# A first stretch in an order of its own, and new pauses between merged steps, in a two-layer decoder kernel

## Chip, cores and metric

The kernel runs on one core of a Trainium2 chip. The metric is device time in microseconds (us), median of three executions. TensorE is called PE in the profile, VectorE DVE, ScalarE ACT, GpSimd POOL and SyncE, which issues most DMAs, SP.

## What is computed

Four sequences ("batches" b = 0 to 3) of 1024 tokens and 256 channels go through two layers; the context has 77 tokens of 192 channels. Cut to what matters:

```python
x = x + attn0(layernorm(x))    # 16 heads of 16: causal softmax(q k^T / 4 + alibi) v, then w_proj
x = x + xattn0(layernorm(x))   # softmax((x Wq)(ctx Wk)^T / 8)(ctx Wv) Wo + bo, 16 heads of 64
x = x + ffn0(layernorm(x))     # ternary weights, int8-like activations, silu(gate) * up, inner 1024
x = x + attn1(layernorm(x))    # 16 heads: (q k)^2 with log-sigmoid gates in place of softmax
x = x + xattn1(layernorm(x))   # as xattn0, 8 heads
x = x + ffn1(layernorm(x))     # blockwise fp4 weights and activations, inner 704
return x
```

## The kernel before, in words

**One order for all engines.** `schedule()` writes one list of steps by hand-set costs. Each engine walks the same list and carries out its own part of each step, so each engine's queue, SP's with its DMAs too, has the steps in the order of the list. `merged(*streams)` interleaves streams: each has a total cost and a begin and end between 0 and 1, and the stream whose spent cost divided by `total / (end - begin)` is least gives the next step (`begin` is where its count starts). A step's cost is thus the room that the other streams get behind it; a `pause` step is a cost only and is dropped from the list. A stream whose costs add up to more than its declared total runs on alone when the others are done.

**Attention of layer 0.** A group n is 4 of the 16 heads of a batch; there are 16 groups, four to a batch. `front_steps(0, b)` is layer norm (`stats_a`, `norm_a`), transposes (`xnT`, L820) and eight products `qk` (L841), each followed by `cut`: ACT (L1748) and DVE (L1280) and ACT (L1755) and DVE (L1284) split the product into three bf16 parts and SP stores them in two DMAs; the parts have two buffers, so the ACT of cut q waits for the store of cut q - 2. `load(n)` (SP, L2181 and on) brings a group's queries SQ and keys SK back, for which all eight cuts must have been stored, into one of two buffers, which the exponentials of group n - 2 must have left. `maxima_steps(n)`: 48 products (PE L881), each reduced by DVE (L1343 with the mask, L1347 without), then `max_cut` and `max_rows`, through DRAM into SQ. `exponentials_steps(n)`: per fill a product (L898), a mask (L901), ACT's exponential (L1789) and products with V (`pv`, L915), at the end of a half `out` (ACT copies the sum) and `normalise` (PE transposes it, L820). The maxima of group n + 1 stand beside the exponentials of group n, from 0.25 to 0.85 of them. `values_steps` makes V (L871).

**Beside the attention** stand other streams, phase by phase. Phase 0 (batch 0 of attention) has `fold_steps(0)` and `ternary_steps()`: the fold is eight rounds j for layer 0 (four for layer 1), and a round is two `fold_kv` (L1034), four `fold_A` (L1042) and four `fold_V` (L1052), each result copied by ACT (L1724, L1856, L1860) into one of four buffers and stored by SP (L2228, L2235) as 154 KB, and `fold_load(j + 2)`. Phase 1 has cross attention and feed-forward of batch 0 (`cross_steps`, `ffn0_steps`), then the fold of layer 1; phases 2 to 8 follow in the same way; `cross1` and `ffn1_steps` stand beside the attention of layer 1 (powers instead of exponentials: L968, ACT L1822 and L1827, DVE L1397, POOL L2039, PE L988). After phase 8 the cross attention and feed-forward of the last batch run with nothing beside them.

**The beginning.** SP loads batch 0, constants and weights, then batches 1 to 3 (`load_x`, 1 MB each), and then walks the list. `opening_steps()` is the front of batch 0, `load(0)`, `load(1)`, the maxima of group 0 from 0.3 to 1 beside the values, and the exponentials of group 0 with the maxima of group 1. `schedule()` has the opening chained ahead of the rest of batch 0 as the attention side of phase 0, with 219,100 declared, against 58,000 for fold and ternary steps.

Of the kernel before, what the change touches and what calls it, by code (L numbers as in the profile page):

```python
# [14 lines left out]
BATCH, T, C = 4, 1024, 256  # L15
# [64 lines left out]
FRONT0, FRONT1, VALUES, MAXIMA, EXPS, OUT, POWERS = 18800, 23900, 6800, 10400, 19500, 8000, 22500  # L80
LN_COST, START_COST = 4000, 8000

# [103 lines left out]
def exponentials_steps(n):  # L186
    for half in range(2):
        last = half * TPB + 2
        for i, h in fills_of(half):
            yield ("exp", n, half, i, h), 0  # L190
            if h == (2 if i == last else HG - 1):
                if i >= 2:
                    for kt in key_tiles(half, i - 2):
                        yield ("pv", n, half, kt), 0
            yield ("pause",), 0.85 * HALF
        for i in range(last - 1, last + 1):
            yield ("pause",), 400
            for kt in key_tiles(half, i):
                yield ("pv", n, half, kt), 0
        yield ("out", n, half), 800  # L200
        yield ("normalise", n, half), 300


def powers_steps(n):
    for half in range(2):
# [14 lines left out]
        for i in range(last - 1, last + 1):  # L220
            yield ("pause",), 400
            for kt in key_tiles(half, i):
                yield ("weigh", n, half, kt), 0
        yield ("out_both", n, half), 800
        yield ("near", n, half), 0
# [9 lines left out]
def first_layer_steps(b):  # L235
    n = b * NG
    for g in range(1, NG):
        if n + g + 1 < BATCH * NG or g < NG - 1:
            yield ("load", n + g + 1), 0
            beside = [(exponentials_steps(n + g), EXPS, 0.0, 1.0), (maxima_steps(n + g + 1), MAXIMA, 0.25, 0.85)]  # L240
            if g == 1:
                nl, nb = (0, b + 1) if b + 1 < BATCH else (1, 0)
                if nl:
                    yield ("load_attn_w",), 0
                beside.append((front_steps(nl, nb), FRONT1 if nl else FRONT0, 0.0, 1.0))
            yield from merged(*beside)
        else:
            yield from exponentials_steps(n + g)
    if b + 1 < BATCH:
        yield from values_steps(0, b + 1)  # L250
        yield ("load", n + NG + 1), 0
        yield from merged((exponentials_steps(n + NG), EXPS, 0.0, 1.0), (maxima_steps(n + NG + 1), MAXIMA, 0.25, 0.85),
                          (out_projection_steps(b), OUT, 0.1, 0.8))
    else:
# [5 lines left out]
def opening_steps():  # L260
    yield from front_steps(0, 0)
    yield ("load", 0), 0
    yield ("load", 1), 0
    yield from merged((maxima_steps(0), MAXIMA, 0.3, 1.0), (values_steps(0, 0), VALUES, 0.0, 1.0))
    yield from merged((exponentials_steps(0), EXPS, 0.0, 1.0), (maxima_steps(1), MAXIMA, 0.0, 0.85))
# [14 lines left out]

def fold_steps(l):
    yield ("fold_begin", l), 0
    for c in range(2):
        yield ("ctxT", l, c), 0
    yield ("pause",), 1000
    last = XHEADS[l] * DH // P
    for j in range(last):
        for which in range(2):
# [4 lines left out]
        for hh in range(2):  # L293
            for bp in range(2):
                yield ("fold_V", l, j, hh, bp), 900
        if j + 2 < last:
# [54 lines left out]
def ffn0_steps(b):  # L351
    def pieces(t, stage):
# [4 lines left out]
        elif stage in (2, 3):  # L357
            yield ("b_gate", b, t, stage - 2), 560
            yield ("b_up", b, t, stage - 2), 560
            if stage == 3:  # L360
                yield ("b_quant", b, t), 0
        elif stage == 4:
            yield ("b_hT", b, t), 750
        else:
            yield ("b_down", b, t), 1100
    yield ("b_begin", b), START_COST
# [3 lines left out]
def ffn1_steps(b):  # L370
    nk = -(-FF1 // P)

    def pieces(t, stage):
# [7 lines left out]
        elif stage in (3, 4):  # L381
            yield ("f_gate", b, t, stage - 3), 3.4 * HALF1
            yield ("f_up", b, t, stage - 3), 3.4 * HALF1
            if stage == 4:
                yield ("f_hscale", b, t), 400
        elif stage == 5:
            for i in range(4):
                yield ("f_hround", b, t, i), 270
        elif stage == 6:
            for k0 in range(0, nk, TPB):  # L390
                yield ("f_hT", b, t, k0), 300
        else:
# [16 lines left out]
def schedule():  # L409
    round0 = FRONT0 + VALUES + NG * (EXPS + MAXIMA) + OUT  # L410
    last0 = FRONT1 + VALUES + (NG - 1) * EXPS + (NG - 2) * MAXIMA + OUT
    round1 = FRONT1 + VALUES + NG * POWERS
    opening = FRONT0 + VALUES + EXPS + 2 * MAXIMA
    cross0, cross1, weights0, weights1, weights_fp4, ffn0, ffn1 = 78000, 48000, 58000, 25000, 43800, 47000, 94000
    phases = [(chained(opening_steps(), first_layer_steps(0)), opening + round0,
               chained(fold_steps(0), ternary_steps()), weights0)]
    for b in range(1, BATCH):
# [5 lines left out]
    for b in range(1, BATCH):  # L423
        phases.append((second_layer_steps(b), round1 if b < BATCH - 1 else NG * POWERS,
                       after_attention_steps(1, b - 1), cross1 + ffn1))
    order = []
    for attention, cost_a, other, cost_b in phases:
# [116 lines left out]
def build(nc, x, ctxt, w, consts, out):  # L544
# [4 lines left out]
    with ExitStack() as ctx:  # L549
# [1589 lines left out]
        def sync_program(e):  # L2139
# [5 lines left out]
            def begin():  # L2145
# [7 lines left out]
                            ).then_inc(proj_w_here, 16)  # L2153
                for b in range(1, BATCH):
                    load_x(b)

            def cut(l, b, q):
# [11 lines left out]
            def load(n):  # L2169
# [19 lines left out]
                else:  # L2189
# [5 lines left out]
                                ).then_inc(SK_here[i], 16)  # L2195
                    e.dma_start(SK[i][L1_ROWS + 3:L1_ROWS + 6, :, :], gate_dram[b][0:3, hs, :]).then_inc(SK_here[i], 16)

            def load_attn_w():
# [135 lines left out]
```

## Time and profile before

| | before |
|---|---|
| median of 3 runs | 2891.38 us (2889.19 to 2899.01) |
| profiled execution | 2891.56 us, its span 2890.3 us |
| PE busy | 2325.6 us, 80% |
| DVE busy | 1931.8 us, 67% |
| ACT busy | 1397.5 us, 48% |
| POOL busy | 705.4 us, 24% |
| mean granted PE clock | 0.901 |

The profiled execution's own time is 1.3 us above its span, and 0.2 us above the median. Busy shares are means over stages with different limits, so the rows further down are read by stretch.

### The profile page before, as it was taken

The page shows a single profiled execution, that of the slowest core. Times are in us where ns is not written, and L with a number is a line of the kernel's source. Part 1 is how long each engine was busy: PE and PEld are TensorE (multiplying, and loading weights), DVE is VectorE, ACT ScalarE, POOL GpSimd, SP SyncE. Part 2 cuts the span into 40 slices and gives each one's busy share as a digit, 9 for nine tenths or more (in the row PEclk, how much of TensorE's full clock was granted, in tenths as well). Part 3 has the DMA queues.
Part 4 walks back from the last instruction along what each step waited for, and adds up shares of the span by engine and source line. Part 5 has one row for each costly group of instructions (what it writes and reads, how often), then busy time and mean ns, then how long its engine had stood idle before and what let it go on. Part 6 is the DMA issues. An engine that isn't in the chain of part 4 may idle for free. (4 is left out here: it accounts for less than half of the span.)

```text
span 2890.3 us, 41795 instructions
## 1 busy us (share of the span) xinstructions
PE 2325.6 (80%) x15518; PEld 1364.8 (47%) x15518; DVE 1931.8 (67%) x4866; ACT 1397.5 (48%) x2697; POOL 705.4 (24%) x896
## 2 busy tenths in 40 slices
PE   4897879877889776688778887787988698879767
PEld 2443435434445433345345544544555355546545
DVE  2753577668465797576866668757766676678667
ACT  2454433334533343344545566645755576656411
POOL 0010002100022002221023432434444354435323
PEclk8898989979989987899989989988999899989889
DMA  6344321111412103311221121222121222120000
GB/s 169 73 113 100 93 83 30 40 47 41 123 39 52 47 2 74 88 39 26 53 54 30 40 64 29 45 58 42 32 51 35 65 55 45 30 54 9 27 31 15
DMA packets 95368, 154.65 MB, mean 54 GB/s; under 512 B 12062, under 2 KB 79782, under 8 KB 88542
## 3 DMA queue, kind: packets, MB, share of 16 engines
q1 hardware_dynamic: 87358, 120.85, 18.6%
q0 software_dynamic: 7808, 31.13, 3.5%
q8 instruction: 123, 2.02, 0.3%
q14 instruction: 79, 0.65, 0.1%
HBM read 102.92 MB, written 49.02 MB: 53 GB/s over the span
## 5 line engine op out<-in xcount | busy, mean ns | idle before, releaser
L1789 ACT ACTIVATE prob<-bank 128x512 f32<-128x512 f32 x576 | 326.7, 600 | 334.8 <-PE bank L898 176.6
L1827 ACT ACTIVATE prob<-prob 128x512 f32<-128x512 f32 x576 | 341.3, 631 | 110.9 <-DVE prob L1397 109.5
L1343 DVE CUSTOM_DVE_ANT_0 bank<-bank,mask_qk 128x128 f32<-128x128 f32 (+3 forms) x512 | 245.1, 504 | 154.0 <-PE bank L881 152.6
L881 PE MATMUL bank<-SK,SQ 102*128 102x512 bf16 (+3 forms) x768 | 227.8, 358 | 97.2 <-DMA SK<-const_ones_rows 38.7
L898 PE MATMUL bank<-SQ,SK 105*128 105x512 bf16 (+3 forms) x768 | 238.8, 354 | 50.5 <-DMA SQ<-max_dram 15.0
L1090 PE MATMUL bank<-arena 128*128 128x385 f32 (+2 forms) x640 | 251.2, 520 | 30.6 <-DMA arena<-VO_dram 25.5
L2039 POOL TENSOR_TENSOR prob<-prob,Y 128x256 f32<-128x256 f32 (+1 forms) x320 | 208.8, 666 | 268.9 <-ACT prob L1827 266.2
L1118 PE MATMUL bank<-arena 128*128 128x256 f32 (+1 forms) x960 | 258.6, 397 | 5.2 <-ACT arena L1915 5.1
L820 PE MATMUL bank<-ident,arena 128*128 128x128 f32 (+4 forms) x772 | 132.4, 300 | 126.4 <-POOL arena L2083 41.7
L1397 DVE TENSOR_SCALAR prob<-bank 128x512 int32<-128x512 int32 x288 | 191.5, 681 | 48.6 <-PE bank L968 48.4
L1724 ACT ACTIVATE arena<-bank 128x256 f32<-128x256 f32 (+5 forms) x260 | 132.1, 511 | 189.0 <-PE bank L820 65.9
L968 PE MATMUL bank<-SQ,SK 96*128 96x512 bf16 (+3 forms) x768 | 194.1, 343 | 32.2 <-DVE prob L1397 29.0
L1118 PEld LDWEIGHTS bank<-arena 128*128 128x128 f32 (+1 forms) x960 | 181.5, 197 | 65.6 <-issue 29.1
L1173 PE MATMUL bank<-arena 128*128 128x352 f32 x512 | 185.8, 494 | 19.9 <-ACT arena L1724 19.9
L2083 POOL TENSOR_TENSOR arena<-arena 128x704 f32<-128x704 f32 (+1 forms) x92 | 109.4, 1189 | 376.3 <-DVE arena L1591 216.0
L2071 POOL TENSOR_TENSOR arena<-arena 128x616 f32<-128x616 f32 (+1 forms) x64 | 88.2, 1378 | 424.2 <-DVE arena L1500 424.2
L1822 ACT ACTIVATE prob<-bank 128x512 f32<-128x512 f32 x288 | 172.0, 597 | 35.3 <-PE bank L968 35.2
L1347 DVE TENSOR_REDUCE row_max<-bank 128x1 f32<-128x512 f32 x256 | 175.5, 685 | 17.5 <-PE bank L881 17.3
L1486 DVE TENSOR_REDUCE arena<-bank 128x6 f32<-128x462 f32 (+1 forms) x160 | 85.9, 537 | 139.9 <-PE bank L1090 139.7
L881 PEld LDWEIGHTS bank<-SK,SQ 102*128 102x128 bf16 x768 | 73.5, 103 | 222.6 <-issue 57.8
L820 PEld LDWEIGHTS bank<-ident,arena 128*128 128x128 f32 (+4 forms) x772 | 92.8, 149 | 177.5 <-DVE arena L1502 70.0
L1090 PEld LDWEIGHTS bank<-arena 128*128 128x128 f32 x640 | 122.3, 206 | 95.8 <-issue 60.3
(206 smaller groups left out, 4543.2 us busy)
## 6 DMA issues: line engine op xcount, KB each, us to landing
qk_dram<-qk_parts SPq DMA_DIRECT2D x128, 192.0 KB, 2.8
SQ<-qk_dram SPq DMA_DIRECT2D x32, 384.0 KB
SK<-qk_dram SPq DMA_DIRECT2D x32, 384.0 KB
SQ<-qk_dram SPq DMA_DIRECT2D x32, 256.0 KB
SK<-qk_dram SPq DMA_DIRECT2D x32, 256.0 KB
A_dram<-arena SPq DMA_DIRECT2D x48, 154.0 KB
VO_dram<-arena SPq DMA_DIRECT2D x48, 154.0 KB
arena<-fp_gu_dram POOLq DMA_DIRECT2D x4, 1408.0 KB, 6.5
```

What stands on the lines that cost most here:

```text
L820: return e.transpose(bank[0:columns, at:at + rows], src, ident[0:rows, 0:rows])
L881: e.matmul(bank[:, 0:width], SQ[s][0:MAX_ROW, h, t * P:(t + 1) * P], SK[s][0:MAX_ROW, h, k0:k0 + width], start=True, stop=True).then_inc(r ...
L898: mm = e.matmul(bank[:, at:at + width], SK[s][0:L0_ROWS, head, kt * P:(kt + 1) * P], SQ[s][0:L0_ROWS, head, q0:q0 + width], start=True, st ...
L968: mm = e.matmul(bank[:, at:at + width], SK[s][0:L1_ROWS, head, kt * P:(kt + 1) * P], SQ[s][0:L1_ROWS, head, q0:q0 + width], start=True, st ...
L1090: mm = e.matmul(bank[:, 0:n * M], xT[:, t % 2, c, :], A[:, c, h0 * M:(h0 + n) * M], start=c == 0, stop=c == CC - 1)
L1118: mm = e.matmul(bank[:, 0:C], pT[0:m, k, :], VO[0:m, k, :], start=k == 0, stop=k == nk - 1)
L1173: mm = e.matmul(bank[:, 0:HALF1], f_xT[:, t % 2, c, :], f_gu[:, c, c0:c0 + HALF1], start=c == 0, stop=c == CC - 1)
L1343: masked = e.tensor_tensor_reduce(bank[:, 0:width], bank[:, 0:width], mask_qk[:, HALF - width:HALF], 1.0, NEG, ALU.add, ALU.max, to)
L1397: e.tensor_scalar(prob[number % NPROB][:, :].bitcast(I32), bank[:, :].bitcast(I32), 0x7FFFFFFF, None, ALU.bitwise_and).then_inc(vector_emp ...
L1789: e.activation(prob[number % NPROB][:, :], bank[:, :], ACT.Exp).then_inc(scalar_emptied, 1)
L1827: e.activation(pr, pr, ACT.Square, bias=EPS_POW / 2, scale=0.5).then_inc(squared, 1)
L2039: e.tensor_tensor(mine, mine, factors, ALU.mult).then_inc(diag_decayed, 1)
```

## The change

1. The order begins with `merged(front(0, 0), fold rounds 0 to 2)` over the front's whole length, then `load(0)`, `load(1)`. Phase 0 has the rest: maxima 0 and values, and so on, beside fold rounds 3 to 7 and the ternary steps. (`fold_steps(0, 3, 3)` at the end of the line is empty: its `range(3, 3)` has nothing in it.)
2. The maxima of group 0 stand from 0.40 to 0.75 beside the values. In `first_layer_steps` the maxima beside the exponentials of groups g = 1 to 3 of a batch begin at 0.45 in place of 0.25 and end at 0.85 as before; 11 groups' maxima (2, 3, 4, 6, 7, 8, 10, 11, 12, 14, 15) are placed so.
3. SP loads batches 1 to 3 after `load(1)`.
4. Costs: `fold_V` 900 to 675, `weights1` (the fold of layer 1 in phase 1) 25,000 to 11,250, `out` and `out_both` 800 to 920, `b_gate` 560 to 487, `b_down` 1100 to 1265, `f_hscale` 400 to 348, `f_hround` 270 to 310, `f_hT` 300 to 180.

No instruction is added or taken away, and no size is changed.

```diff
--- before.py
+++ after.py
@@ -78,7 +78,7 @@
...
 FRONT0, FRONT1, VALUES, MAXIMA, EXPS, OUT, POWERS = 18800, 23900, 6800, 10400, 19500, 8000, 22500
-LN_COST, START_COST = 4000, 8000
+LN_COST, START_COST, FOLD = 4000, 8000, 6000
 
@@ -197,7 +197,7 @@
...
                 yield ("pv", n, half, kt), 0
-        yield ("out", n, half), 800
+        yield ("out", n, half), 920
         yield ("normalise", n, half), 300
@@ -221,7 +221,7 @@
...
                 yield ("weigh", n, half, kt), 0
-        yield ("out_both", n, half), 800
+        yield ("out_both", n, half), 920
         yield ("near", n, half), 0
@@ -237,7 +237,7 @@
...
             yield ("load", n + g + 1), 0
-            beside = [(exponentials_steps(n + g), EXPS, 0.0, 1.0), (maxima_steps(n + g + 1), MAXIMA, 0.25, 0.85)]
+            beside = [(exponentials_steps(n + g), EXPS, 0.0, 1.0), (maxima_steps(n + g + 1), MAXIMA, 0.45, 0.85)]
             if g == 1:
@@ -250,7 +250,7 @@
...
         yield from merged((exponentials_steps(n + NG), EXPS, 0.0, 1.0), (maxima_steps(n + NG + 1), MAXIMA, 0.25, 0.85),
-                          (out_projection_steps(b), OUT, 0.1, 0.8))
+                          (out_projection_steps(b), OUT, 0.10, 0.80))
     else:
@@ -258,10 +258,7 @@
...
 def opening_steps():
-    yield from front_steps(0, 0)
-    yield ("load", 0), 0
-    yield ("load", 1), 0
-    yield from merged((maxima_steps(0), MAXIMA, 0.3, 1.0), (values_steps(0, 0), VALUES, 0.0, 1.0))
+    yield from merged((maxima_steps(0), MAXIMA, 0.40, 0.75), (values_steps(0, 0), VALUES, 0.0, 1.0))
     yield from merged((exponentials_steps(0), EXPS, 0.0, 1.0), (maxima_steps(1), MAXIMA, 0.0, 0.85))
@@ -278,13 +275,14 @@
...
 
-def fold_steps(l):
-    yield ("fold_begin", l), 0
-    for c in range(2):
-        yield ("ctxT", l, c), 0
-    yield ("pause",), 1000
+def fold_steps(l, first=0, end=None):
     last = XHEADS[l] * DH // P
-    for j in range(last):
+    if first == 0:
+        yield ("fold_begin", l), 0
+        for c in range(2):
+            yield ("ctxT", l, c), 0
+        yield ("pause",), 1000
+    for j in range(first, end or last):
         for which in range(2):
@@ -292,7 +290,7 @@
...
             for bp in range(2):
-                yield ("fold_V", l, j, hh, bp), 900
+                yield ("fold_V", l, j, hh, bp), 675
         if j + 2 < last:
@@ -355,14 +353,14 @@
...
         elif stage in (2, 3):
-            yield ("b_gate", b, t, stage - 2), 560
+            yield ("b_gate", b, t, stage - 2), 487
             yield ("b_up", b, t, stage - 2), 560
...
         else:
-            yield ("b_down", b, t), 1100
+            yield ("b_down", b, t), 1265
     yield ("b_begin", b), START_COST
@@ -379,16 +377,16 @@
...
         elif stage in (3, 4):
-            yield ("f_gate", b, t, stage - 3), 3.4 * HALF1
-            yield ("f_up", b, t, stage - 3), 3.4 * HALF1
+            yield ("f_gate", b, t, stage - 3), 3.40 * HALF1
+            yield ("f_up", b, t, stage - 3), 3.40 * HALF1
             if stage == 4:
-                yield ("f_hscale", b, t), 400
+                yield ("f_hscale", b, t), 348
         elif stage == 5:
             for i in range(4):
-                yield ("f_hround", b, t, i), 270
+                yield ("f_hround", b, t, i), 310
         elif stage == 6:
             for k0 in range(0, nk, TPB):
-                yield ("f_hT", b, t, k0), 300
+                yield ("f_hT", b, t, k0), 180
         else:
@@ -410,10 +408,10 @@
...
     round1 = FRONT1 + VALUES + NG * POWERS
-    opening = FRONT0 + VALUES + EXPS + 2 * MAXIMA
-    cross0, cross1, weights0, weights1, weights_fp4, ffn0, ffn1 = 78000, 48000, 58000, 25000, 43800, 47000, 94000
+    opening = VALUES + EXPS + 2 * MAXIMA
+    cross0, cross1, weights0, weights1, weights_fp4, ffn0, ffn1 = 78000, 48000, 58000, 11250, 43800, 47000, 94000
     phases = [(chained(opening_steps(), first_layer_steps(0)), opening + round0,
-               chained(fold_steps(0), ternary_steps()), weights0)]
+               chained(fold_steps(0, 3), ternary_steps()), weights0 - 3 * FOLD)]
     for b in range(1, BATCH):
@@ -423,7 +421,8 @@
...
                        after_attention_steps(1, b - 1), cross1 + ffn1))
-    order = []
+    order = [step for step, _ in merged((front_steps(0, 0), FRONT0, 0.0, 1.0), (fold_steps(0, 0, 3), 3 * FOLD, 0.0, 1.0))]
+    order += [("load", 0), ("load", 1)] + [step for step, _ in fold_steps(0, 3, 3)]
     for attention, cost_a, other, cost_b in phases:
@@ -2151,9 +2150,6 @@
...
                             ).then_inc(proj_w_here, 16)
-                for b in range(1, BATCH):
-                    load_x(b)
-
             def cut(l, b, q):
@@ -2195,6 +2191,10 @@
...
 
+                if n == 1:
+                    for other in range(1, BATCH):
+                        load_x(other)
+
             def load_attn_w():
```

## Rows read from the trace of the kernel before

**Rows 1.** Two stretches of the first 331 us: busy time, granted clock, DMA.

```profile
core 0: us, PE busy (x) PEld busy (x) DVE busy (x) ACT busy (x) POOL busy (x), PEclk, DMA share, GB/s
...
77.00:109.00 32.00, 23.09 (x89) 12.22 (x89) 25.00 (x86) 5.71 (x12) 0.00 (x0) 0.82 0.38 86
109.00:331.00 222.00, 196.78 (x1213) 100.96 (x1214) 120.49 (x404) 124.64 (x241) 14.16 (x16) 0.94 0.36 84
```

**Rows 2.** Timeline, start: start, duration, engine, idle before, releaser.

```profile
21.17 1.23 PE L1023 MATMUL bank<-ident,arena 77*96 77x77 f32 x8 [21.17 <-DMA arena<-in_ctx]
...
28.23 1.04 PE L820 MATMUL bank<-ident,xn_a 128*128 128x128 f32 x8
...
31.65 1.98 PE L841 MATMUL bank<-xnT,attn_w 128*128 128x512 f32 x4 [0.69 <-ACT xnT L1724]
...
33.67 0.60 ACT L1748 ACTIVATE qk_parts<-bank 128x512 bf16<-128x512 f32 x1 [2.07 <-PE bank L841]
...
56.82 0.60 ACT L1748 ACTIVATE qk_parts<-bank 128x512 bf16<-128x512 f32 x1 [1.05 <-DMA qk_dram<-qk_parts]
```

**Rows 3.** Timeline of TensorE, first product of the maxima.

```profile
76.95 1.65 PE L881 MATMUL bank<-SK,SQ 102*128 102x128 bf16 x5 [23.70 <-issue]
```

**Rows 4.** TensorE's waits, 109 to 1460 us: total, times, longest.

```profile
PE bank L881 <- DMA SK<-const_ones_rows: 38.7, 8, 9.2
...
PE bank L820 <- POOL arena L2083: 6.8, 2, 3.9
...
PE bank L820 <- ACT outT L1796: 5.4, 9, 0.7
```

**Rows 5.** Timeline of TensorE where maxima waited: groups 2, 3, 4, 7, 11.

```profile
164.27 0.33 PE L881 MATMUL bank<-SK,SQ 102*128 102x128 bf16 x2 [2.99 <-DMA SK<-const_ones_rows]
...
235.56 0.48 PE L881 MATMUL bank<-SK,SQ 102*128 102x128 bf16 x2 [9.18 <-DMA SK<-const_ones_rows]
...
287.18 0.48 PE L881 MATMUL bank<-SK,SQ 102*128 102x128 bf16 x2 [8.92 <-DMA SK<-const_ones_rows]
...
531.19 0.48 PE L881 MATMUL bank<-SK,SQ 102*128 102x128 bf16 x2 [7.33 <-DMA SK<-const_ones_rows]
...
922.50 0.48 PE L881 MATMUL bank<-SK,SQ 102*128 102x128 bf16 x2 [6.09 <-DMA SK<-const_ones_rows]
```

**Rows 6.** Groups by line and shape: TensorE's fold products, busy and mean.

```profile
L1052 PE MATMUL bank<-arena 128*77 128x256 f32 x192 | 50.8, 388 | 0.2 <-DVE row_max L1347 0.2
...
L1042 PE MATMUL bank<-arena 128*128 128x308 f32 x96 | 36.0, 461 | 0.6 <-DVE row_max L1347 0.2 <-ACT arena L1856 0.2
...
L1034 PE MATMUL bank<-arena 96*128 96x308 f32 x96 | 31.4, 476 | 0.7 <-ACT arena L1724 0.6
```

**Rows 7.** The page, part 6: issue, count, size, us to landing.

```profile
qk_dram<-qk_parts SPq DMA_DIRECT2D x128, 192.0 KB, 2.8
```

**Rows 8.** A stretch full of loads, columns as in group 1.

```profile
64.00:70.00 6.00, 0.00 (x0) 0.00 (x0) 0.00 (x0) 0.00 (x0) 0.00 (x0) 0.50 1.04 187
```

**Rows 9.** The page, part 5: VectorE's reductions of the maxima.

```profile
L1343 DVE CUSTOM_DVE_ANT_0 bank<-bank,mask_qk 128x128 f32<-128x128 f32 (+3 forms) x512 | 245.1, 504 | 154.0 <-PE bank L881 152.6
...
L1347 DVE TENSOR_REDUCE row_max<-bank 128x1 f32<-128x512 f32 x256 | 175.5, 685 | 17.5 <-PE bank L881 17.3
```

**Rows 10.** Stretches with the maxima of groups 3, 7 and 8.

```profile
235.00:261.00 26.00, 24.98 (x134) 11.48 (x135) 23.46 (x80) 15.47 (x28) 0.00 (x0) 0.91 0.22 63
...
531.00:575.00 44.00, 41.26 (x198) 22.69 (x199) 35.59 (x100) 17.71 (x32) 3.66 (x2) 0.93 0.00 1
603.00:660.00 57.00, 40.60 (x179) 14.73 (x178) 54.53 (x181) 19.83 (x34) 1.35 (x2) 0.73 0.08 28
```

**Rows 11.** The stretch with the fold of layer 1.

```profile
717.00:779.00 62.00, 60.01 (x312) 36.14 (x313) 24.36 (x73) 36.79 (x76) 0.00 (x0) 0.94 0.36 106
```

**Rows 12.** Timeline of TensorE behind that fold.

```profile
791.98 1.12 PE L820 MATMUL bank<-ident,xn_b 128*128 128x128 f32 x4 [10.12 <-DVE xn_b L1255]
...
801.05 2.65 PE L1090 MATMUL bank<-arena 128*128 128x462 f32 x3 [7.31 <-DMA arena<-VO_dram]
```

## The prediction

> **What bounds the kernel now.** The page first: PE is busy for 80% of the span, DVE for 67% (the table above), so no engine is the bound throughout, and what counts is read by stretch. The table of stretches comes next [rows 1]. From 109 to 331 us PE is busy 196.8 of 222 us and DVE 120.5: PE is the bound there, apart from holes. From 77 to 109 us it is the other way round: DVE is busy 25.0 of 32 us with the maxima of group 0, and PE fits 23.1 us in beside it. The timeline then shows the way to that point. PE stands idle for 21.2 us, until the context has landed; the first fold round is ahead of the transposes, which start at 28.23 us, and the products qk at 31.65 us; the parts of cut 0 are begun by ACT at 33.67 us and those of cut 7 at 56.82 us, so a cut takes 23.15 / 7 = 3.3 us, and PE, which needs 1.9 to 2.0 us for a qk, is not what paces them [rows 2]. The operands of group 0 can be loaded only after the last cut is stored, so PE then stands still for 23.7 us, until 76.95 us [rows 3]. Last the waits of PE in the rest of layer 0's attention: the largest is again for loaded keys, 38.7 us in 8 pieces [rows 4], of which five, 3.0, 9.2, 8.9, 7.3 and 6.1 us, stand ahead of maxima that the change moves, 34.5 us together [rows 5].
>
> **Term A, the front: 9 us lost.** SP now has the context's load directly behind the weights and not behind 3 MB for batches 1 to 3, so PE should start some 8 us sooner than at 21.2 us. But ahead of the transposes it gets three more `fold_A` and a first `fold_V`; the costs put them there (the front's first 4000 of 18,800 is 0.21; the fold's 1000 + 2400 of 18,000 is 0.19). I take qk 0 as 3 us sooner. From there to qk 7 the fold has 16,300 - 5000 = 11,300 units left at 5100 a round, 2.2 rounds. A round costs PE (31.4 + 36.0 + 50.8) / 12 = 9.85 us, over the 12 rounds of both layers [rows 6]. So between two qk stand 2.2 x 9.85 / 7 = 3.1 us of fold beside 1.9 us of qk: 5.0 us a cut in place of 3.3. The front's end moves by 7 x 1.7 - 3 = +9 us. Bounds: with 0.3 us less per product at full clock and a sooner start, 4.4 us a cut, +4 us. Above: a store of a cut lands 2.8 us after its issue [rows 7], and the ACT of cut q + 2 waits for it. Between them now stand fold stores of 154 KB, two or three to a cut; at the 187 GB/s of a stretch in which the loads fill the DMA engines [rows 8] each is 0.8 us. If two lie ahead of each store, a cut takes up to 6.5 us, and the front ends 19 us later. I take 5.0, as the fold stores can run in the gaps between the cuts' own.
>
> The Trainium skill (DMA: Bandwidth & Descriptors, "Queues, rings and completion order") says that on each DMA engine the descriptors of one ring are taken in ring order. By that rule a cut's store is always behind the fold stores issued before it, which gives the upper figure: the sum would be 10 us worse. By the same rule the moved loads of batches 1 to 3, now behind `load(1)`, can't hold up groups 0 and 1.
>
> **Moved loads: 0.** 3 MB at 187 GB/s [rows 8] are 17 us, from about 90 us on; batch 1's layer norm is first wanted beside group 1's exponentials, behind the maxima of groups 0 and 1. Without that cover DVE would stand for what is left of the 17 us. Behind them on SP stand the first stores of round 3, and four buffers free from round 2 cover these.
>
> **Term B, fold work taken ahead of the wait: 16 us won.** Before, PE had done two `fold_kv`, four `fold_A` and three `fold_V` of round 0 by 76.95 us: 2.6 + 3.0 + 3.2 = 8.8 us. Now it has three rounds, and behind the first two `values` the `fold_kv` and two `fold_A` of round 3: 29.6 + 2.6 + 1.5 = 33.7 us. So 25 us of PE work leave the stretch from 77 to 331 us [rows 1]. Where DVE is the bound this is worth nothing: 32 us with group 0, and about 54 us with groups 3 and 4, so 25 x (254 - 86) / 254 = 16.5 us. Bounds: 8 (DVE bounds more of it, as the maxima are denser) and 25.
>
> **Term C, the maxima from 0.45: 17 us won.** The group's load is not in PE's way if exponentials are ahead of the maxima: the 16 groups fill some 1350 us (the stretch of [rows 4]), 84 us each, a fifth is 17 us, more than the longest wait of 9.2 us, and so all of the 34.5 us goes [rows 5]. Against that the reductions, (245.1 + 175.5) / 16 = 26 us of DVE per group [rows 9], stand in 0.4 of the group and not in 0.6. In group 3's stretch DVE is busy 23.5 of 26 us and PE 25.0 [rows 10]; without a third of the exponentials PE needs some 20 us there and DVE still 23, which with the gaps as now takes 25 us, so one us is saved inside and 5 to 6 us of PE work come outside: 4.5 us lost. Group 4 is alike. In groups 7 and 11 DVE has 35.6 and PE 41.3 of 44 us [rows 10]; both fall to 32 or 33, so 2 us each. In groups 8 and 12 DVE bounds inside (54.5 of 57 us) and much of the rest, 0 to 2 us each; in the five others PE bounds inside, 0 to 1. Sum 17 us lost, 34.5 - 17 = 17.5 us won. Bounds: 34 us won (no cost), 15 us lost (three times the cost).
>
> **Term D, the fold of layer 1: 4 us lost.** Phase 1's other side declares 136,250 but spends 125,272 + 21,400 = 146,672, so its last 10,400 units, two rounds, run alone, 20 us of PE. In the stretch in which they stood PE was busy 60.0 of 62 us [rows 11], so the attention part gets shorter by about what the tail takes. I add 2 us a round for what PE waits for ACT between `fold_kv` and `fold_A`. Bounds: behind the fold PE waited 10.1 us for DVE's layer norms and 7.3 us for the fold's own stores to come back [rows 12]; the norms could be done during the tail, 10 us won; and if only half of the attention beside it shrinks, 10 us lost.
>
> **Term E, the small costs: 5 us won.** `out` gives the copy of the sum more cover, and `f_hT` comes later behind its rounding; the waits they can touch directly are 5.4 and 6.8 us in layer 0's part [rows 4]. I take half of this, rounded down. Neither layer-1 pauses nor those of `ffn0` change a stream's sum by over 1.2%. Their bounds are the shifts of a whole order, 15 us won and 12 lost, about half a per cent of the span either way. The last batch's cross attention and feed-forward run alone, so costs don't alter their order: 0.
>
> **Sum**, against the profiled execution's 2891.6 us (0.2 above the median): +9 - 16.5 - 17.5 + 4 - 5 = -26, 2866 us.
>
> **The rivals.** (1) *All waits go and nothing comes back*: A +4, B -25, C -34, D 0, E 0 are -55, but DVE's share of 67% speaks against so clean a gain; I put it at -45, 2846 us. (2) *The waits are moved, not removed*: PE waits for DVE at the denser maxima as long as it did for keys; C is 0, E 0, so +9 - 16.5 + 4 = -3.5, 2888 us: no change to speak of. For it speaks that PE and DVE are within 2 us of each other in group 3's stretch. (3) *Slower: VectorE is starved and then crowded.* The 11 groups' exponentials last some 11 x 84 = 930 us; a fifth, 186 us, now has no reductions, and where DVE bounds (groups 8, 12 and part of others) time it idles there is never made up. At a quarter of it, 47 us, C is 47 - 34.5 = +12.5, and the total, without E, +9 - 16.5 + 12.5 + 4 = +9, 2901 us. It decides from a loss of that size, 4.2 us a group. Against it: in these groups other DVE work is at hand. (4) *The ring rule*: the front ends 19 us later, everything else as forecast, 2876 us; that is inside the forecast's own range.
>
> **How the numbers follow.** Forecast with (4), 2852 to 2880 us: 0.55. Rival (1): 0.17. Rival (2): 0.15. Rival (3): 0.13. From no change this kernel's measurement can tell about 0.3%, 8.7 us. Faster: 0.55 + 0.17 = 0.72; same: rival (2), 0.15; slower 0.13. The range must leave out 0.2 at most, so it takes in rival (1) and (2) and the near half of (3): 2838 to 2897 us; the forecast's own is 2852 to 2880.
>
> **What would show it.** A: the first maxima at about 86 us in place of 76.95, cuts 5.0 us apart, and a hole before the maxima of some 14 to 17 us. B: the last `fold` product of layer 0 still near the end of phase 0, but that phase's end (331 us) 20 us or more sooner. C: no wait of maxima for keys in groups 2, 3, 4, 7, 11, but more waits of PE for DVE at L881 and L898. D: two fold rounds alone between group 8 and group 9. I am wrong if cuts come at 6.5 us or slower, or if the stretch from group 6 to group 12 is longer than before.

## The result and the profile after

| | before | after |
|---|---|---|
| median | 2891.11 us (2889.19 to 2899.01, 4 runs) | 2859.55 us (2853.33 to 2863.15, 4 runs) |
| ratio | | 0.9891, 95% interval 0.9873 to 0.9910 |
| profiled execution, span | 2891.56, 2890.3 us | 2863.15, 2861.9 us |

32 us faster, where 26 had been forecast. The profiled execution after is 3.6 us above its median. The lines of PE, ACT and DVE are one lower in the new file than before (L880 is L881 of before, L1747 is L1748).

The page's part 1 after. The instructions are the same, so PE's share rises as the span falls; PE is also busy 9 us longer for the same 15,518 matmuls:

```profile
PE 2335.0 (82%) x15518; PEld 1374.5 (48%) x15518; DVE 1935.4 (68%) x4866; ACT 1397.9 (49%) x2697; POOL 699.8 (24%) x896
```

The front, from the timeline after, answers to [rows 2, 3]: context landed, first and last cut begun by ACT, first maxima.

```profile
12.03 1.23 PE L1022 MATMUL bank<-ident,arena 77*96 77x77 f32 x8 [12.03 <-DMA arena<-in_ctx]
...
28.24 0.60 ACT L1747 ACTIVATE qk_parts<-bank 128x512 bf16<-128x512 f32 x1 [1.22 <-PE bank L840]
...
59.07 0.60 ACT L1747 ACTIVATE qk_parts<-bank 128x512 bf16<-128x512 f32 x1 [2.20 <-DMA qk_dram<-qk_parts]
...
80.12 4.64 PE L880 MATMUL bank<-SK,SQ 102*128 102x128 bf16 x15 [14.70 <-issue]
```

PE starts 9 us sooner, the first cut begins 5.4 us sooner, a cut takes (59.07 - 28.24) / 7 = 4.4 us and not 3.3, and the maxima begin 3.2 us later, with a hole of 14.7 us ahead of them in place of 23.7.

The stretches after, columns as in [rows 1]; the first answers to the time up to 77 us, the second is the part of it from the first cut to the last, the third answers to the line of 77 to 109 us, the rest to 109 us and on:

```profile
0.00:80.00 80.00, 50.59 (x180) 31.87 (x180) 20.04 (x56) 32.74 (x67) 6.53 (x14) 0.93 0.71 176
...
28.00:59.00 31.00, 30.90 (x108) 18.56 (x107) 9.69 (x14) 18.74 (x39) 0.00 (x0) 1.00 0.75 194
...
80.00:110.00 30.00, 23.67 (x80) 12.02 (x81) 24.79 (x86) 3.23 (x6) 0.00 (x0) 0.74 0.74 177
...
262.00:325.00 63.00, 45.23 (x273) 21.48 (x273) 44.89 (x106) 22.82 (x42) 0.00 (x0) 0.84 0.37 104
325.00:379.00 54.00, 43.76 (x282) 23.02 (x281) 28.15 (x92) 23.80 (x43) 3.04 (x4) 0.91 0.34 82
```

From the first cut to the last PE is busy 30.9 of 31 us, with a granted clock of 1.00: with three fold rounds beside it, the front is paced by PE.

The stretches of before with the exponentials of groups 3 and 4, which answer to the last two:

```profile
271.00:331.00 60.00, 49.75 (x314) 26.94 (x314) 27.18 (x92) 30.35 (x58) 0.00 (x0) 0.91 0.28 62
331.00:411.00 80.00, 54.01 (x288) 26.78 (x286) 52.11 (x138) 24.57 (x44) 3.04 (x4) 0.78 0.43 123
```

Phase 0 ends with group 4, at 411 us before and 379 after: as much as the whole gain of 32 us is there already. Of the 23 us by which groups 3 and 4 got shorter together, 15 are busy time of PE (103.8 to 89.0 us): fold work that had stood here (the last fold product of layer 0 stands at 331.5 us before and at 258.6 us after). DVE's ternary steps moved from group 4's stretch (52.1 to 28.2 us busy) to group 3's (27.2 to 44.9).

PE's waits after, 109 to 1460 us, answer to [rows 4]:

```profile
PE bank L1089 <- DMA arena<-VO_dram: 27.0, 2, 18.8
...
PE bank L880 <- DVE row_max L1342: 14.0, 13, 5.5
PE bank L880 <- DVE row_max L1346: 13.1, 15, 2.4
...
PE bank L880 <- DMA SK<-const_ones_rows: 7.5, 2, 4.3
...
PE bank L880 <- DMA SQ<-const_alibi_q: 6.2, 2, 5.5
```

The maxima's wait for keys is down from 38.7 to 7.5 us. Another 6.2 us are now put down to the alibi rows of SQ, which the same `load` brings and for which the maxima did not wait before, so the wait for loaded operands is down to 13.7 us. Group 3 waits 5.5 us of it and group 4 3.2; behind the fold of layer 1 one wait of 18.8 us stands:

```profile
763.82 3.42 PE L1089 MATMUL bank<-arena 128*128 128x462 f32 x4 [18.84 <-DMA arena<-VO_dram]
```

Before there were two there, 10.1 and 7.3 us [rows 12].

**Marks along the way.** Every group's load is issued by SP when the exponentials two groups back have ended, so the time at which it issues SK's alibi rows (at mark 16, SK's gate rows) marks how far a kernel has come: at mark n + 2 the exponentials of group n have ended. From the SP timelines, in us; the number is that of the load. Mark 6 is about the end of phase 0, 10 of phase 1, and 16 of layer 0's attention. The runs are described below.

| mark | before | open | max | w1 | max+w1 | after | l1 back | + max 0.25 | late tern | two rounds |
|---|---|---|---|---|---|---|---|---|---|---|
| 1 | 69.8 | 70.7 | 68.5 | 69.0 | 69.7 | 72.4 | 71.2 | 71.6 | 71.2 | 64.7 |
| 5 | 333.5 | 321.5 | 323.5 | 332.0 | 324.6 | 326.6 | 325.5 | 335.0 | 312.2 | 301.6 |
| 6 | 410.4 | 387.4 | 402.1 | 409.4 | 401.6 | 380.8 | 379.6 | 389.7 | 379.5 | 374.5 |
| 7 | 520.9 | 503.5 | 513.9 | 520.8 | 503.2 | 490.4 | 489.0 | 507.9 | 484.8 | 479.0 |
| 8 | 589.3 | 571.5 | 574.1 | 587.3 | 559.4 | 546.3 | 544.9 | 573.3 | 540.6 | 534.9 |
| 9 | 676.0 | 658.0 | 664.6 | 663.2 | 633.9 | 623.0 | 621.5 | 651.4 | 616.9 | 611.4 |
| 10 | 783.2 | 763.8 | 771.2 | 788.1 | 758.2 | 745.9 | 744.3 | 773.9 | 739.7 | 733.4 |
| 16 | 1397.0 | 1374.4 | 1391.8 | 1404.9 | 1374.6 | 1358.9 | 1353.7 | 1383.4 | 1349.3 | 1343.7 |
| span | 2890.3 | 2865.0 | 2884.8 | 2897.9 | 2866.7 | 2861.9 | 2846.8 | 2879.2 | 2844.7 | 2836.7 |

A column is one execution, some us from its kernel's median (that of the opening alone is 6 us below it); ratios are from all runs. The order of "after" and "l1 back" is the same until mark 16, and their marks there are 5.2 us apart, so a difference of 5 us late in the table shows nothing by itself.

Mark 16 comes 38 us sooner after the change, and the rest, layer 1, takes 10 us more (1503.0 for 1493.3 us).

### The profile page after: what moved, and what is told of

It is laid out like the page before. It is cut to its first block and busy times, and to the rows that moved or that the text cites. A ratio compares the mean times of both kernels' runs of the same rounds, so it can differ in the third digit from the quotient of the medians.

```text
span 2861.9 us, 41776 instructions
## 1 busy us (share of the span) xinstructions
PE 2335.0 (82%) x15518; PEld 1374.5 (48%) x15518; DVE 1935.4 (68%) x4866; ACT 1397.9 (49%) x2697; POOL 699.8 (24%) x896
## 5 line engine op out<-in xcount | busy, mean ns | idle before, releaser
L880 PE MATMUL bank<-SK,SQ 102*128 102x512 bf16 (+3 forms) x768 | 217.4, 355 | 82.3 <-DVE row_max L1342 15.2
L897 PE MATMUL bank<-SQ,SK 105*128 105x512 bf16 (+3 forms) x768 | 231.6, 350 | 31.0 <-DVE row_max L1342 9.3
L2082 POOL TENSOR_TENSOR arena<-arena 128x704 f32<-128x704 f32 (+1 forms) x92 | 109.2, 1187 | 379.6 <-DVE arena L1590 211.4
L880 PEld LDWEIGHTS bank<-SK,SQ 102*128 102x128 bf16 x768 | 72.0, 103 | 200.8 <-DVE row_max L1342 51.8
```

The costliest lines, as they stand in the source:

```text
L880: e.matmul(bank[:, 0:width], SQ[s][0:MAX_ROW, h, t * P:(t + 1) * P], SK[s][0:MAX_ROW, h, k0:k0 + width], start=True, stop=True).then_inc(r ...
L897: mm = e.matmul(bank[:, at:at + width], SK[s][0:L0_ROWS, head, kt * P:(kt + 1) * P], SQ[s][0:L0_ROWS, head, q0:q0 + width], start=True, st ...
```

## The experiments

Kernels of one batch ran on one chip. The kernel before had medians of 2889.05, 2893.51 and 2889.00 us in the three batches, so batches are compared by ratio.

### First batch: each large part alone

**The opening alone (open).** Edit to the changed kernel: every other part undone, here in short.

```diff
-            beside = [..., (maxima_steps(n + g + 1), MAXIMA, 0.45, 0.85)]
+            beside = [..., (maxima_steps(n + g + 1), MAXIMA, 0.25, 0.85)]
-    fold_V 675, weights1 11250, out and out_both 920, b_gate 487, b_down 1265, f_hscale 348, f_hround 310, f_hT 180
+    fold_V 900, weights1 25000, out and out_both 800, b_gate 560, b_down 1100, f_hscale 400, f_hround 270, f_hT 300
```

> The kernel before with the opening alone (rounds 0 to 2 of the fold beside the front, batches 1 to 3 loaded after group 1, maxima of group 0 at 0.40 to 0.75). Theory 1, the forecast's terms A and B: 9 us lost at the front and 16 won behind it, less the 6 us by which the front was overrated, so 2878 us (ratio 0.995), with group 4's exponentials no shorter than before (80 us). Theory 2, the traces after the change: most of the 32 us by which phase 0 got shorter is this part, as the fold leaves the ternary steps an earlier place: 2864 us (0.990), with group 4's exponentials down to some 55 us.

Measured: 2872.31 us, ratio 0.9947 (0.9929 to 0.9965), so 15 us faster. In its trace mark 6 is 23 us sooner than before, group 5 gives 6 of these back, and the stretch of group 4 is 66 us and not 77. It is the largest part by itself. The ratio is theory 1's (0.995), which is twice the forecast's own net for A and B (7.5 us); group 4's 66 us lie between the two theories. In this run groups 3 and 4 together (mark 4, at 269.0 us, to mark 6) take 118 us, against 134 before.

**Later maxima alone (max).** Edit to the kernel before:

```diff
-            beside = [(exponentials_steps(n + g), EXPS, 0.0, 1.0), (maxima_steps(n + g + 1), MAXIMA, 0.25, 0.85)]
+            beside = [(exponentials_steps(n + g), EXPS, 0.0, 1.0), (maxima_steps(n + g + 1), MAXIMA, 0.45, 0.85)]
```

> The kernel before with the maxima of groups g = 1 to 3 begun at 0.45 alone. Theory 1, term C: the waits of groups 2, 3, 4, 7 and 11 for keys go (34.5 us) and 17 us come back at denser maxima, 2874 us (0.994). Rival 2: the waits are only moved to VectorE, 2890 us (1.000). Rival 3: VectorE is starved and crowded, 2900 us or more.

Measured: 2886.11 us, ratio 0.9994 (0.9984 to 1.0005). PE's waits in this run, 109 to 1460 us:

```profile
PE bank L898 <- DMA SQ<-max_dram: 12.3, 3, 6.4
PE bank L881 <- DVE row_max L1343: 11.5, 14, 2.9
PE bank L898 <- DVE row_max L1343: 11.0, 10, 2.8
PE bank L881 <- DVE row_max L1347: 10.7, 12, 2.8
...
PE bank L881 <- DMA SQ<-const_alibi_q: 9.0, 2, 4.8
...
PE bank L881 <- DMA SK<-const_ones_rows: 3.3, 1, 3.3
```

The wait for keys fell by 35 us (38.7 to 3.3), but 9.0 us at groups 3 and 4 are now a wait for SQ's rows of the same load. Only 3 us of named waits for the reductions came back in turn, at L881 (16.3 and 3.6 before, 11.5 and 10.7 now: +2) and at L898 (11.4 and 7.2 before, 11.0 and 8.4 now: +1). Up to mark 16, before and with later maxima:

```profile
0.00:1397.00 1397.00, 1103.36 (x5992) 601.51 (x5992) 901.11 (x2568) 572.01 (x1075) 159.70 (x174) 0.89 0.28 68
0.00:1391.80 1391.80, 1112.05 (x5992) 604.57 (x5992) 902.53 (x2568) 570.44 (x1075) 159.52 (x174) 0.89 0.28 68
```

PE stands idle 14 us less (279.8 us for 293.6), but the same 5992 matmuls keep it busy 9 us longer, so 5 us are left. By the marks groups 1 to 4 win 7 us and group 6 8 more, group 7 gives back 4, and group 9 (marks 10 to 11), with a front beside it, 9. The time is rival 2's, the waits are not. Two executions with the same order up to mark 16, "after" and "l1 back", are 3 us apart in busy and 8 us in idle time there, so these shares are rough.

**A smaller weights1 alone (w1).** Edit to the kernel before: 25000 to 11250.

> The kernel before with weights1 at 11,250 alone; the fold keeps 25,000 of cost, so 13,750 units, 2.7 rounds, run alone behind group 8. Theory 1, term D: 4 to 6 us lost, 2896 us (1.002). Theory 2, the traces: 16 us are lost between groups 8 and 9, but groups 6 and 7 get shorter by as much or more, since less of the cross attention and feed-forward stands beside them: 2886 to 2891 us (0.998 to 1.000).

Measured: 2896.97 us, ratio 1.0031 (1.0016 to 1.0045), 9 us slower: theory 1, somewhat more than its figure. Group 7 is 11 us shorter and group 8 18 us longer.

**Layer 1's four costs undone (l1 back).** Edit to the changed kernel:

```diff
-        yield ("out_both", n, half), 920
+        yield ("out_both", n, half), 800
-                yield ("f_hscale", b, t), 348
+                yield ("f_hscale", b, t), 400
-                yield ("f_hround", b, t, i), 310
+                yield ("f_hround", b, t, i), 270
-                yield ("f_hT", b, t, k0), 180
+                yield ("f_hT", b, t, k0), 300
```

> The changed kernel with the four costs that act only in layer 1 (out_both, f_hscale, f_hround, f_hT) set back. Theory 1, term E: their part of the 5 us is lost again, 2862 us. Theory 2, the traces: the stretch from the first group of layer 1 to the last batch's cross attention is 10 to 12 us longer than before, and these costs are the cause: 2849 us, faster than both kernels.

Measured: 2847.80 us, ratio 0.9861 (0.9845 to 0.9877): theory 2. From mark 16 to the end it takes 1493.1 us, the kernel before 1493.3 and the changed kernel 1503.0. These costs lose some 10 us (9 by the ratios), and without them the change gives 41. The two stretches, after and without these costs:

```profile
1358.90:2861.90 1503.00, 1237.67 (x9528) 774.14 (x9528) 1036.22 (x2298) 828.50 (x1623) 540.35 (x722) 0.90 0.17 40
1353.70:2846.80 1493.10, 1224.45 (x9528) 767.48 (x9528) 1030.14 (x2299) 826.39 (x1623) 545.68 (x722) 0.91 0.17 40
```

With the costs PE stands idle 3 us less and is busy 13 us longer for the same 9528 matmuls: in these traces the loss is in the matmuls' own time, at a mean clock of 0.90 for 0.91, and not in PE's waits.

### Second batch: parts taken from the version above

**No fold round alone.** Edit to "l1 back": weights1 11250 to 25000.

> The changed kernel with layer 1's four costs set back (2848 us) and now weights1 at 25,000 again, so that no round of the fold runs alone. Theory 1: the tail costs what weights1 alone cost in the kernel before, about 9 us, so 2839 us (0.983). Theory 2: with shorter fold rounds the tail is what makes groups 6 to 8 short and is paid back by them, 2848 us or more.

Measured: 2855.87 us, ratio 0.9871 (0.9851 to 0.9892), not told apart from 0.9861: theory 2. So what costs 9 us by itself costs nothing here that can be measured. With the tail, groups 5 to 7 are 27 us shorter in company (241.9 us for 268.8) and group 8 20 us longer (122.8 for 103.3); alone they were 12 shorter and 18 longer.

**Maxima at 0.25 again (+ max 0.25).** Edit to "l1 back": 0.45 to 0.25.

> The same kernel (2848 us) with the maxima of groups g = 1 to 3 at 0.25 again. Theory 1: later maxima gain nothing here either, as in the kernel before, where they gave 1.5 us: 2848 us. Theory 2: they go with the new opening, which leaves a longer load in front of groups 3 and 4 (12 us waits for keys in the run with the opening alone): 2860 us.

Measured: 2875.38 us, ratio 0.9938 (0.9919 to 0.9958), 22 us slower by the ratios: theory 2's direction and nearly twice its size: what gave 2 us alone gives 22 in company. By the marks 10 of 30 us are lost in phase 0, the rest in groups 5 to 7. Its waits for keys are 39.9 us in 8 pieces, up to 12.2 us:

```profile
PE bank L880 <- DMA SK<-const_ones_rows: 39.9, 8, 12.2
```

Up to mark 16, this run and "l1 back":

```profile
0.00:1383.40 1383.40, 1106.83 (x5990) 604.04 (x5990) 899.70 (x2568) 569.35 (x1074) 159.86 (x174) 0.89 0.28 68
0.00:1353.70 1353.70, 1099.91 (x5990) 600.51 (x5990) 899.33 (x2568) 569.76 (x1074) 159.47 (x174) 0.90 0.29 70
```

Of the 30 us, 23 are idle time of PE (276.6 us for 253.8) and 7 its busy time. Alone the later maxima took away 14 us of idle time and added 9 of busy time, so the two differ in both.

**The feed-forward's costs in layer 0.** Edit to "l1 back": `b_gate` 487 to 560, `b_down` 1265 to 1100.

> The same kernel (2848 us) with b_gate and b_down at 560 and 1100 again. Theory 1, term E: the feed-forward's costs of layer 0 change next to nothing, 2848 us. Theory 2: opening, maxima and weights1 by themselves make 8 us of the 43 by which this kernel is faster, and these two costs are the largest thing not yet undone, 2860 us or more, lost in groups 6 to 14.

Measured: 2858.51 us, ratio 0.9883 (0.9863 to 0.9903). The two costs are worth some 6 us by the ratios, but the intervals of 0.9861 and 0.9883 overlap; the marks put it 7 us behind at mark 10. It is not the large remainder that theory 2 looked for.

**The ternary steps at the end of phase 0 (late tern).** Edit to "l1 back":

```diff
-               chained(fold_steps(0, 3), ternary_steps()), weights0 - 3 * FOLD)]
+               chained(fold_steps(0, 3), ternary_steps()), 34500)]
```

> The same kernel (2848 us) with phase 0's other side declared as its true sum, 34,500, so that the ternary steps end with the phase and not at 86% of it. Theory 1: this part of the phase is bound by TensorE's work and the place doesn't matter, 2848 us. Theory 2: group 4's exponentials got shorter, 80 to 54 us, because VectorE's ternary steps no longer meet the maxima of group 5 and the end of the phase; set back there, 10 to 20 us are lost, 2858 to 2868 us.

Measured: 2845.60 us, ratio 0.9836 (0.9815 to 0.9856), theory 1's time or a little better. Mark 5 comes 13 us sooner and mark 6 at the same time: group 4 takes 67 us and not 54, and group 3 is shorter by as much. So the ternary steps' place sets which of the two groups is short, as theory 2 had it, but not the time of both. What shortened the two together is the opening, which takes the fold work out of them: 134 us before, 118 with the opening alone, 134 with the later maxima alone (marks 4 to 6).

### Third batch

**Which of layer 1's costs.** Edit to "l1 back": `out_both` 800 to 920.

> The changed kernel with f_hscale, f_hround and f_hT set back but out_both at 920 (0.986 with all four set back, 0.989 with none). Theory 1: the feed-forward's costs make the loss of 12 us in layer 1, so out_both at 920 changes nothing: 0.986. Theory 2: the longer room behind out_both delays PE's next transposes and is the cause: 0.989 to 0.990.

Measured: 2847.95 us, ratio 0.9860 (0.9846 to 0.9875): `out_both` alone does nothing that the times show (in its trace the part from mark 16 on takes 1496.0 us, 3 more than without it), so nearly all of the loss is that of `f_hscale`, `f_hround` and `f_hT`, the three costs of `ffn1_steps`.

**Maxima and weights1 together (max+w1).** Edit to the kernel before: 0.25 to 0.45 and 25000 to 11250.

> The kernel before with the maxima at 0.45 and weights1 at 11,250 together; alone they gave 0.9994 and 1.0031. Theory 1, both act by themselves: 1.0025. Theory 2: denser maxima pay where less of the cross attention and feed-forward stands beside them, which a smaller weights1 brings about in groups 5 to 8: 0.995 or less, with group 9 begun 20 us sooner than the sum of the two traces says.

Measured: 2872.64 us, ratio 0.9946 (0.9933 to 0.9959). Alone they gave 0.9994 and 1.0031. Mark 9 is 42 us sooner, where the two alone were 11 and 13: 18 us from acting together, as theory 2 had it. How the time divides shows in the stretches. With weights1 alone, groups 5 and 6:

```profile
409.00:521.00 112.00, 99.24 (x502) 55.43 (x503) 74.37 (x191) 46.61 (x87) 26.63 (x27) 0.93 0.21 47
521.00:587.00 66.00, 56.41 (x309) 31.57 (x308) 44.49 (x118) 22.46 (x42) 6.22 (x4) 0.90 0.14 27
```

With both:

```profile
402.00:503.00 101.00, 93.75 (x501) 52.86 (x499) 73.01 (x185) 46.61 (x87) 26.54 (x27) 0.99 0.21 49
503.00:559.00 56.00, 52.68 (x313) 29.18 (x310) 44.34 (x118) 22.58 (x42) 6.20 (x4) 1.00 0.17 32
```

The matmuls are the same in number (502 and 501), but PE is busy 5.5 us less for them: the granted clock is 0.99 and not 0.93, so nearly all of the stretch is at 2.4 GHz. The other 5.5 us of the 11 are idle time. In group 6 it is 1.00 for 0.90. Group 5 with the maxima alone, and before:

```profile
402.00:514.00 112.00, 103.54 (x515) 59.23 (x515) 79.45 (x196) 47.24 (x87) 29.19 (x29) 0.94 0.20 46
...
410.00:521.00 111.00, 103.62 (x519) 59.72 (x523) 80.11 (x198) 47.39 (x87) 29.06 (x29) 0.94 0.21 47
```

So a change of order can pay twice, once as idle time and once in the matmuls' own time. But the sum of the idle time does not say which clock goes with it: before, PE is idle 7.4 us in group 5 at 0.94, and with both changes 7.2 us at 0.99.

**Batches 1 to 3 loaded at the beginning again.** Edit to "l1 back": `load_x(1)` to `load_x(3)` back behind the weights.

> The changed kernel with layer 1's four costs set back (0.986) and batches 1 to 3 loaded at the beginning again. Theory 1, term A: the context lands 9 us later and the front is bound by TensorE's work, so the first maxima come 6 to 9 us later and the kernel loses as much: 0.989. Theory 2: the front is paced by the cuts' stores, so a late start is made up: first maxima within 2 us of 78, 0.986.

Measured: 2853.52 us, ratio 0.9878 (0.9865 to 0.9892), 5 us slower, with intervals that overlap. The context lands at 20.3 us in place of 11.4, and the first maxima come at 85.6 in place of 77.6:

```profile
85.64 4.64 PE L880 MATMUL bank<-SK,SQ 102*128 102x128 bf16 x15 [13.78 <-DMA SQ<-const_alibi_q]
```

Theory 1: with three fold rounds beside it the front has no slack, and all 8 us of the late start are there at the first maxima. What is left of them in the whole kernel is less sure.

**Two fold rounds beside the front (two rounds).** Edit to "late tern" (declared again as the true sum, now with one more round):

```diff
-               chained(fold_steps(0, 3), ternary_steps()), 34500)]
+               chained(fold_steps(0, 2), ternary_steps()), 39600)]
-    order = [step for step, _ in merged((front_steps(0, 0), FRONT0, 0.0, 1.0), (fold_steps(0, 0, 3), 3 * FOLD, 0.0, 1.0))]
+    order = [step for step, _ in merged((front_steps(0, 0), FRONT0, 0.0, 1.0), (fold_steps(0, 0, 2), 2 * FOLD, 0.0, 1.0))]
```

> The version with the ternary steps at the end of phase 0 (0.9836) with two fold rounds beside the front in place of three; the other six stand in phase 0. Theory 1, terms A and B: the front gets some 5 us shorter (3.6 us a cut in place of 4.6) and 10 us of TensorE's work come back behind it, of which 0.66 count: net 0 to 2 us lost, 0.984. Theory 2: the front is paced by the stores of the cuts, so it gets no shorter and the whole 7 to 10 us are lost: 0.987.

Measured: 2837.53 us, ratio 0.9817 (0.9805 to 0.9830), the lowest of all, though its interval overlaps that of "late tern". Both theories had it slower. Its cuts and first maxima:

```profile
25.32 0.60 ACT L1747 ACTIVATE qk_parts<-bank 128x512 bf16<-128x512 f32 x1 [2.07 <-PE bank L840]
50.16 0.60 ACT L1747 ACTIVATE qk_parts<-bank 128x512 bf16<-128x512 f32 x1
...
71.12 4.64 PE L880 MATMUL bank<-SK,SQ 102*128 102x128 bf16 x15 [14.61 <-issue]
```

A cut takes (50.16 - 25.32) / 7 = 3.55 us, near the 3.3 without any third of a round beside it, and the maxima begin 7 us sooner. Of these, 5 us are left at mark 6: by these two traces the third round costs 7 us in the front and is worth 2 behind it.

## Why the prediction was right, and where its steps missed

The time, 2859.55 us, lies in the range (2838 to 2897), 6 us from the forecast and faster, as forecast. That it came so near is in part luck: the front and the fold work taken ahead of it together gave 8 us more than forecast and weights1 alone cost 5 more, the small costs of layer 1 lost 9 us where 5 had been forecast as won, and the later maxima gave 2 us or 22 by their company, for 17.5.

- **A, the front, +9 forecast, +3.2 measured.** The path was right, as PE is busy 30.9 of the 31 us between the first cut and the last; the mis-sized term is the pace: 5.0 us a cut forecast, 4.4 measured, which was the lower bound, with its reason: full clock. I priced a fold round at 9.85 us, a mean that holds matmuls at 1.2 GHz too; 7 x (4.4 - 1.9) / 2.2 = 8.0 us is what a round took here, at a granted clock of 1.00. The start came 5.4 us sooner and not 3. The moved loads are what brings it: without them the first maxima come 8 us later.
- **The ring rule** of the Trainium skill (DMA: Bandwidth & Descriptors, "Queues, rings and completion order") would have made it 6.5 us a cut. A cut took 4.4 us, and ACT's waits for the cuts' stores are 8.5 us in 5 pieces after and 8.7 in 5 before, so the fold stores ahead in the ring did not hold the cuts' back by a measurable time. PE, which paces this stretch, stood idle for 0.1 us of it. The order itself is not tested by this; at a mean DMA share of 0.71 up to 80 us its price was nothing that shows.
- **B, the fold work taken ahead, -16.5 forecast, about -24 measured at the end of phase 0.** Mark 6 of the opening alone is 23 us sooner, with a mark 1 that is 0.9 us later; group 5 gives 6 of these back, so that A and B together are -15 in the whole kernel, for -7.5 forecast. The step that failed is the stretch, "from 77 to 331 us", as the end of phase 0: the phase holds group 4 as well and ends at 411 us. The discount for stretches bound by DVE was too large for that point: 24 of the 25 us of PE work that were moved show there. "Phase 0 20 us or more sooner" came true, at 379 and not 411 us; the other sign did not, as the last fold product of layer 0 stands at 258.6 us, two groups before the phase's end. It isn't linear: by the trace of "two rounds" the third round is worth 2 us behind the front.
- **C, later maxima, -17.5 forecast; 2 us alone, 22 us in company.** Of the 34.5 us of waits in groups 2, 3, 4, 7 and 11, 25 went: groups 3 and 4 still wait 5.5 and 3.2 us for their load, though a fifth of a group was to be more than the longest wait. Waits for the reductions rose, at L880 from 20 to 27 us. The step that failed is to take the term as one that stands by itself and at a fixed time of the matmuls. Alone it gave 2 us, close to rival 2's nothing, and there 9 of the 14 us of idle time that went came back as longer matmuls. What it is worth hangs on what else stands beside the groups.
- **D, layer 1's fold, +4 forecast; +9 alone, nothing in company.** The rounds run alone cost by themselves what the bound had (10 lost), and DVE's norms were done during them as the lower bound had it: the 10.1 us wait is gone. But the wait for the fold's own stores to come back took its place, 18.8 us for 7.3, so nothing was won. In company groups 5 to 7, with less beside them, win 27 us by the marks and pay back the 20 of group 8.
- **E, the small costs, -5 forecast; +9 measured for layer 1's four; `b_gate` and `b_down` some -6, within the intervals.** Wrong in sign for layer 1: the costs of `ffn1_steps` lose 10 us. The step that failed is that these costs work through the waits right behind them: in "l1 back" and after, PE's idle time is the same to within 3 us and its busy time 13 us apart, a term that the sum did not have. By how many us each of the three does it was not tried, nor why the loss falls on some batches and not on others: between marks 17 and 21, 21 and 25, 25 and 29 the changed kernel is 3.5 us slower, 3.0 faster and 7.1 slower than "l1 back". `out` and `fold_V` were not undone in company, so their shares are not known.
- Rivals 1 and 3 didn't come about. The later maxima make the kernel slower neither in company nor alone, as rival 3 had it. "l1 back" reaches rival 1's time (2846 us), but with waits for loads left.

Still open: why the maxima at 0.45 win nothing in group 5 in the kernel before (111.8 us for 110.5) and 10 us with a smaller weights1 (101.6 for 111.4). Clock and idle time show what changed there, not which step set it off. Nor is it shown why the whole gives 41 us with layer 1's costs back when opening, later maxima and weights1 by themselves give 8: of the difference, the pair of maxima and weights1 makes up 23 us (0.9946 for 1.0025), and the other 10 lie between `b_gate`, `b_down`, `out`, `fold_V` and what the parts do together.

## What to carry to other kernels

Fill a wait with moved work only up to the slack that is there: here two rounds beside the front kept its pace at 3.5 us a cut (3.3 before), and the third moved the first maxima by 7 us and won 2 of them back. Price a change of order in the company that it will have; two edits that gave 0.9994 and 1.0031 alone gave 0.9946 together. And undo the parts of a winning change one at a time: three of its costs were losing 10 us, and with these out, the ternary steps late and one fold round less the kernel is at 0.9817 and not 0.9891 (neither of the last two is clear of the intervals by itself; together they are).

## What the hardware showed beyond what was expected

The granted clock can carry half of a gain, or take back most of one. Group 5's 502 matmuls took 99.2 us of busy time at a mean of 0.93 and 501 of them 93.8 at 0.99, for nearly the same mix of steps; PE was idle for 12.8 of 112 us in the first and for 7.2 of 101 in the second. Elsewhere it went the other way: with the later maxima alone the 5992 matmuls up to mark 16 took 9 us more while PE's idle time fell by 14, and with layer 1's costs the 9528 behind it took 13 us more at an idle time 3 us shorter. Busy time is thus not a constant of the work in this kernel, and a sum of "PE work moved" taken at mean durations is off by as much. What decides the clock of a stretch is not told by its idle time alone, and no run here isolates it.
